# The order of 512-column and 256-column matmuls in the first layer's aggregation

## The chip, the cores and the metric

The kernel runs on one core of a Trainium2 chip. The metric is the device time of one execution in microseconds; the kernel before was timed three times, with a median of 1211.13 us (1209.8 to 1213.26). A separate, profiled execution gave the trace.

## The reference

Two graph layers over 4096 nodes with 256 features. The first multiplies the dense 4096 x 4096 adjacency matrix by the features, applies a 256 x 256 weight with bias and relu, adds the input and normalises. The second is self-attention whose scores get the adjacency matrix added twice, with a residual and a normalisation again. All is fp32.

```
agg = jnp.matmul(adj, x);  out = jnp.matmul(agg, W.T) + b;  x1 = layernorm(x + relu(out))
a = q @ k.T * scale + adj + adj;  out = softmax(a) @ v;  layernorm(x1 + out)
```

## The kernel before, in words

Nodes are cut into 32 tiles of 128. Each fp32 operand is split into a high part (`HI`, rounded to the fp32r type) and the rest (`LO`), and a product is summed from three of the four partial products: HI x HI, HI x LO and LO x HI.

The first layer is reordered as adj @ (x @ W.T). First, Y = x @ W.T is computed and kept split in `rhs_split`, for each of 32 key tiles 512 columns: 256 of HI, then 256 of LO. Then comes the aggregation, function `aggregate` of the TensorE program. For each of 32 output tiles it goes over four chunks (`AC`) of eight key tiles (`JA`). For one key tile it does two matmuls: L470 takes the HI part of the adjacency block as stationary operand and streams all 512 columns, Y's HI and LO, into the whole PSUM bank `o_bank`; L472 takes the LO part of the adjacency block and streams Y's 256 HI columns into the bank's second half, columns 256 to 511. VectorE adds the halves afterwards (L841, L844). So there are 2048 matmuls here, 1024 of each width, each with its own load of a 128 x 128 stationary operand.

The order of the work is written out by hand for each engine, with semaphores between them. At a chunk's start TensorE waits for `a_ready`; at a chunk's end the last 256-column matmul increments `a_used`. SyncE loads the adjacency blocks into `a_raw` (L288), ScalarE rounds them into `a_split` HI (L675), VectorE subtracts for `a_split` LO (in the helper at L802) and increments `a_ready`. `a_split` has two slots of a whole output tile. VectorE works in the order: the sum of tile t (`first_layer`, L841 to L798), then the four LO parts of tile t + 2. GpSimd finishes the normalisation of each tile and stores it.

After the aggregation come projections for the second layer (`project_z`, `project_v`: `three_passes`, L410 to L412) with transposes between them, and then the second layer: scores by `three_passes` in 512-column matmuls into `s_pair`, and `attend` (L577, L579), which has the same pair of matmuls as the aggregation, with `pT_split` as stationary operand and the same shapes. Neither is touched by the change. The outer loop over tiles is a hardware loop of two tiles; inside it all matmuls are written out.

Of the kernel before, what the change touches and what calls it, by code (L numbers as in the profile page):

```python
# [32 lines left out]
N, D, P = 4096, 256, 128  # L33
TILES = N // P
# [6 lines left out]
JA = ACW // P  # L41
# [14 lines left out]
HI, LO = 0, 1  # L56
# [11 lines left out]
def two_layers(nc, xT, x, adjT, adj, w0T, wq, wk, wvT, b0, bq, bk, bv, eye, to_tile_in,  # L68
# [10 lines left out]
    def at(name, shape, dt, offset):  # L79
        return nc.alloc_sbuf_tensor_at(name, shape, dt, offset=offset)  # L80

    rhs_split = at("rhs_split", [P, TILES, 2, D], F32R, R_RHS)
    a_split = at("a_split", [P, 2, AC, 2, ACW], F32R, R_X1T)
# [64 lines left out]
    with ExitStack() as ctx:  # L148
        def psum(name):
            return ctx.enter_context(nc.psum_tensor(name, [P, BANK], F32))  # L150
# [7 lines left out]
        o_bank = [psum(f"o_bank{i}")[:, :] for i in range(2)]  # L158
# [248 lines left out]
        def _(pe):  # L407
# [52 lines left out]
            def aggregate(t, slot, again, chunks=range(AC), first=False):  # L460
                if again:
                    pe.wait_ge(agg_read, t - 1)
                for c in chunks:
                    if first:
                        pe.wait_ge(y_ready, 2 * GROUPS * (c + 1) // AC)
                    pe.wait_ge(a_ready, AC * t + c + 1)
                    for j in range(JA):
                        jt = c * JA + j
                        cols = slice(j * P, (j + 1) * P)
                        pe.matmul(o_bank[slot][:, :], a_split[:, slot, c, HI, cols], rhs_split[:, jt, :, :],  # L470
                                  start=(jt == 0), stop=False)
                        done = pe.matmul(o_bank[slot][:, D:2 * D], a_split[:, slot, c, LO, cols],  # L472
                                         rhs_split[:, jt, HI, :], start=False, stop=(jt == TILES - 1))
                    done.then_inc(a_used, 1)

            aggregate(0, 0, False, first=True)
            aggregate(1, 1, False)
            with pe.Fori(1, TILES // 2 - 1) as i:
                aggregate(2 * i, 0, True)
                aggregate(2 * i + 1, 1, True)  # L480
# [778 lines left out]
```

## Time and profile before

| | us |
|---|---|
| median of three runs | 1211.13 |
| the profiled execution itself | 1211.37 |
| its span, first to last instruction | 1209.7 |
| busy: TensorE matmul / its weight load | 1176.3 / 1003.1 |
| busy: VectorE / GpSimd / ScalarE | 813.1 / 600.5 / 496.4 |
| chain that ended last: TensorE's share | 90% |
| of it L470 and L472 (aggregation) | 20% + 10% |
| of it L577 and L579 (attention times values) | 18% + 9% |

The span is what the profiler saw between instructions; the execution itself took 1.67 us more. A matmul's row gives a start, and an end that is modelled; consecutive rows of one engine overlap in the timeline, so the pace of a stretch is read from one start to the next, not from the durations. "PE" is the matmul, "PEld" the load of its stationary operand, which runs beside the matmul before it.

### The profile page before, as it was taken

What the parts mean: (1) busy time and instruction counts of PE and PEld (TensorE: products, weight loads), DVE (VectorE), ACT (ScalarE), POOL (GpSimd) and SP (SyncE); (2) the same over time, 40 slices, a digit from 0 to 9 for tenths busy, and PEclk for the clock granted to TensorE, in tenths of its full rate; (3) what the DMA queues carried; (4) which work ended last, traced back from release to release, by engine and by line L of the source; (5) the groups of instructions that cost most, each with busy time, mean ns of one, the idle gap of its engine ahead of it and who ended that gap; (6) DMA issues with size and microseconds to landing.
All of it is one profiled execution on the core that took longest, in us unless ns stands there. A gap on an engine that the chain in (4) does not pass through costs nothing.

```text
span 1209.7 us, 22226 instructions
## 1 busy us (share of the span) xinstructions
PE 1176.3 (97%) x6266; PEld 1003.1 (83%) x6266; DVE 813.1 (67%) x1384; ACT 496.4 (41%) x741; POOL 600.5 (50%) x1086
## 2 busy tenths in 40 slices
PE   7999999999999999899999999999999999999985
PEld 7888888888888887788888888888888888888874
DVE  6666566566565685767767767767767767767764
ACT  6534334333332572343343343343343343343351
POOL 0277777777777530343443443443444443444443
PEclk9999999999999999899999999999999999999997
DMA  8666766766765588789889988889789789788882
GB/s 257 219 217 213 232 208 219 232 212 217 232 213 172 150 245 227 189 206 210 210 198 218 209 199 220 205 205 214 205 209 217 198 210 211 203 213 209 203 169 48
DMA packets 153000, 249.33 MB, mean 206 GB/s; under 512 B 16560, under 2 KB 111536, under 8 KB 152976
## 3 DMA queue, kind: packets, MB, share of 16 engines
q1 hardware_dynamic: 148416, 236.58, 74.1%
q0 software_dynamic: 4560, 12.46, 3.2%
q8 instruction: 12, 0.20, 0.1%
q14 instruction: 12, 0.10, 0.0%
HBM read 160.89 MB, written 20.97 MB: 150 GB/s over the span
## 4 chain that ended last, share of the span: by engine, by line
PE 90%; DMA 2%; DVE 2%; issue 2%; ACT 1%; POOL 1%; SPq 1%; ACTq 0%; DVEq 0%; POOLq 0%
PE o_bank L470 20%; PE o_bank L577 18%; PE s_pair L410 11%; PE s_pair L412 11%; PE s_pair L411 11%; PE o_bank L472 10%; PE o_bank L579 9%; ACT z_raw L707 1%; DMA dealt<-scores 1%; DMA z_tile<-z_scratch 1%; SPq L364 0%; DMA adj_ring<-in_adj 0%; DMA x_raw<-in_xT 0%; DVE pT L954 0%; DVE pT_split L802 0%
## 5 line engine op out<-in xcount | busy, mean ns | idle before, releaser
L577 PE MATMUL o_bank<-rhs_split,pT_split 128*128 128x512 f32 x1024 | 365.2, 395 | 9.6 <-DVE pT_split L802 6.1
L470 PE MATMUL o_bank<-rhs_split,a_split 128*128 128x512 f32 x1024 | 362.1, 399 | 0.0
L1170 POOL TENSOR_TENSOR pT_split<-pT,pT_split 128x512 fp32r<-128x512 f32 x126 | 163.4, 1297 | 372.3 <-ACT pT_split L749 371.5
L579 PE MATMUL o_bank<-rhs_split,pT_split 128*128 128x256 f32 x1024 | 288.5, 282 | 0.0
L472 PE MATMUL o_bank<-rhs_split,a_split 128*128 128x256 f32 x1024 | 287.6, 281 | 0.0
L749 ACT ACTIVATE pT_split<-pT 128x512 fp32r<-128x512 f32 x252 | 145.5, 624 | 324.9 <-DVE pT L954 324.1
L577 PEld LDWEIGHTS o_bank<-rhs_split,pT_split 128*128 128x128 f32 x1024 | 193.4, 189 | 54.6 <-POOL pT_split L1170 8.6
L470 PEld LDWEIGHTS o_bank<-rhs_split,a_split 128*128 128x128 f32 x1024 | 192.4, 188 | 47.8
L675 ACT ACTIVATE a_split<-a_raw 128x1024 fp32r<-128x1024 f32 x128 | 135.5, 1061 | 212.7 <-DMA a_raw<-in_adjT 175.4
L802 DVE TENSOR_TENSOR pT_split<-pT,pT_split 128x512 fp32r<-128x512 f32 x126 | 128.8, 1022 | 118.8 <-ACT pT_split L749 118.8
L410 PE MATMUL s_pair<-x1T_split,z_tile 128*128 128x512 f32 x512 | 207.0, 404 | 0.2 <-DMA z_tile<-z_scratch 0.2
L412 PE MATMUL s_pair<-x1T_split,z_tile 128*128 128x512 f32 x512 | 204.3, 399 | 0.0
L411 PE MATMUL s_pair<-x1T_split,z_tile 128*128 128x512 f32 x512 | 204.1, 399 | 0.0
L579 PEld LDWEIGHTS o_bank<-rhs_split,pT_split 128*128 128x128 f32 x1024 | 195.3, 191 | 5.8
L954 DVE STREAM_TRANSPOSE pT<-dealt 128x1024 f32<-128x1024 f32 x126 | 156.5, 1242 | 63.9 <-DMA dealt<-scores 59.1
L472 PEld LDWEIGHTS o_bank<-rhs_split,a_split 128*128 128x128 f32 x1024 | 193.4, 189 | 0.0
L742 ACT ACTIVATE scores<-scores,exp_bias 128x1024 f32<-128x1024 f32 x128 | 145.8, 1141 | 110.3 <-DVE exp_bias L947 110.3
L932 DVE CUSTOM_DVE_ANT_0 scores<-s_pair,adj_ring 128x1024 f32<-128x1024 f32 x128 | 155.8, 1217 | 15.0 <-DMA adj_ring<-in_adj 7.2
L802 DVE TENSOR_TENSOR a_split<-a_raw,a_split 128x1024 fp32r<-128x1024 f32 x128 | 148.5, 1220 | 2.0 <-ACT a_split L675 2.0
L412 PEld LDWEIGHTS s_pair<-x1T_split,z_tile 128*128 128x128 f32 x512 | 96.3, 188 | 24.7
L410 PEld LDWEIGHTS s_pair<-x1T_split,z_tile 128*128 128x128 f32 x512 | 96.4, 188 | 22.9 <-issue 0.5
L411 PEld LDWEIGHTS s_pair<-x1T_split,z_tile 128*128 128x128 f32 x512 | 96.7, 189 | 19.0
(111 smaller groups left out, 1079.5 us busy)
## 6 DMA issues: line engine op xcount, KB each, us to landing
a_raw<-in_adjT SPq DMA_DIRECT2D x128, 512.0 KB, 6.0
adj_ring<-in_adj SPq DMA_DIRECT2D x128, 512.0 KB, 5.2
dealt<-scores SPq DMA_DIRECT2D x512, 128.0 KB, 4.0
z_scratch<-z_stage SPq DMA_DIRECT2D x32, 256.0 KB, 3.3
z_tile<-z_scratch SPq DMA_DIRECT2D x32, 256.0 KB, 3.7
x_raw<-in_xT SPq DMA_DIRECT2D x8, 512.0 KB, 4.3
resid<-in_x SPq DMA_DIRECT2D x32, 128.0 KB, 2.3
x_scratch<-normed POOLq DMA_DIRECT2D x32, 128.0 KB, 2.2
```

The lines of the kernel that those rows point to most:

```text
L410: pe.matmul(bank, left(HI), right(HI), start=first, stop=False)
L411: pe.matmul(bank, left(HI), right(LO), start=False, stop=False)
L412: return pe.matmul(bank, left(LO), right(HI), start=False, stop=last)
L470: pe.matmul(o_bank[slot][:, :], a_split[:, slot, c, HI, cols], rhs_split[:, jt, :, :], start=(jt == 0), stop=False)
L472: done = pe.matmul(o_bank[slot][:, D:2 * D], a_split[:, slot, c, LO, cols], rhs_split[:, jt, HI, :], start=False, stop=(jt == TILES - 1))
L577: pe.matmul(o_bank[slot][:, :], pT_split[:, piece % 4, HI, k, :], rhs_split[:, jt, :, :], start=(jt == 0), stop=False)
L579: done = pe.matmul(o_bank[slot][:, D:2 * D], pT_split[:, piece % 4, LO, k, :], rhs_split[:, jt, HI, :], start=False, stop=(jt == TILES - 1))
L742: act.activation(s, s, ACT.Exp, bias=exp_bias[:, slot, :], scale=2.0, accum_out=row_sum_of[:, slot, c:c + 1]).then_inc(p_ready, 1)
L802: return dve.tensor_tensor(out, whole, hi.bitcast(F32), ALU.subtract)
L932: dve.tensor_tensor_reduce(out=scores[:, slot, c * SCW:(c + 1) * SCW], in0=s_pair[c % 2].rearrange("p b n -> p (b n)"), in1=adj_ring[:, c ...
L954: dve.transpose(turned[:, :, :].rearrange("p w (q i) -> p q w i", q=QUADS), dealt[:, c % DR].rearrange("p q (w i) -> p q w i", i=S)).then_ ...
L1170: pool.tensor_tensor(pT_split[:, PP * c % 4, LO], turned[:, 0:GT], pT_split[:, PP * c % 4, HI].bitcast(F32), ALU.subtract).then_inc(pT_lo_ ...
```

## The change

The aggregation's inner loop goes over key tiles in twos. For such a two, TensorE first issues both 512-column matmuls (now L473), then both 256-column ones (now L476). The number of matmuls, their operands, widths, banks and the loads of stationary operands are as before; so are the waits and the increments, at the first and the last matmul of a chunk, and the `start` and `stop` flags fall on the first and the last matmul of a tile as before.

```diff
-                    for j in range(JA):
-                        jt = c * JA + j
-                        cols = slice(j * P, (j + 1) * P)
-                        pe.matmul(o_bank[slot][:, :], a_split[:, slot, c, HI, cols], rhs_split[:, jt, :, :],
-                                  start=(jt == 0), stop=False)
-                        done = pe.matmul(o_bank[slot][:, D:2 * D], a_split[:, slot, c, LO, cols],
-                                         rhs_split[:, jt, HI, :], start=False, stop=(jt == TILES - 1))
+                    for j in range(0, JA, 2):
+                        for part in (HI, LO):
+                            for jj in (j, j + 1):
+                                jt = c * JA + jj
+                                cols = slice(jj * P, (jj + 1) * P)
+                                if part == HI:
+                                    pe.matmul(o_bank[slot][:, :], a_split[:, slot, c, HI, cols],
+                                              rhs_split[:, jt, :, :], start=(jt == 0), stop=False)
+                                else:
+                                    done = pe.matmul(o_bank[slot][:, D:2 * D], a_split[:, slot, c, LO, cols],
+                                                     rhs_split[:, jt, HI, :], start=False, stop=(jt == TILES - 1))
                     done.then_inc(a_used, 1)
```

TensorE at the start of the aggregation, before; `o_bank` is the PSUM bank written, `rhs_split` the streamed operand, `a_split` the stationary one, and the last numbers are partitions and columns.

```order
L444 MATMUL t_bank<-bq_col,bk_col 128x1 x2
L470 MATMUL o_bank<-rhs_split,a_split 128x512 [waits a_ready,y_ready]
L472 MATMUL o_bank<-rhs_split,a_split 128x256
L470 MATMUL o_bank<-rhs_split,a_split 128x512
L472 MATMUL o_bank<-rhs_split,a_split 128x256
```

The same place now.

```order
L444 MATMUL t_bank<-bq_col,bk_col 128x1 x2
L473 MATMUL o_bank<-rhs_split,a_split 128x512 [waits a_ready,y_ready]
L473 MATMUL o_bank<-rhs_split,a_split 128x512
L476 MATMUL o_bank<-rhs_split,a_split 128x256 x2
L473 MATMUL o_bank<-rhs_split,a_split 128x512 x2
L476 MATMUL o_bank<-rhs_split,a_split 128x256 x2
```

The second 512-column matmul has moved ahead of the first 256-column one, and the rhythm has a length of four matmuls in place of two.

TensorE where one chunk ends and the next begins, before.

```order
L470 MATMUL o_bank<-rhs_split,a_split 128x512
L472 MATMUL o_bank<-rhs_split,a_split 128x256
L470 MATMUL o_bank<-rhs_split,a_split 128x512 [waits a_ready,y_ready]
L472 MATMUL o_bank<-rhs_split,a_split 128x256
L470 MATMUL o_bank<-rhs_split,a_split 128x512
```

The same place now.

```order
L473 MATMUL o_bank<-rhs_split,a_split 128x512 x2
L476 MATMUL o_bank<-rhs_split,a_split 128x256 x2
L473 MATMUL o_bank<-rhs_split,a_split 128x512 [waits a_ready,y_ready]
L473 MATMUL o_bank<-rhs_split,a_split 128x512
```

A chunk still ends in a 256-column matmul and the next begins with a 512-column one; a chunk of 16 matmuls holds four of the new rhythm. No other engine's work is moved.

## Rows read from the trace of the kernel before

**Rows 1.** The page's head: span, busy time, granted clock in 40 slices.
```profile
span 1209.7 us, 22226 instructions
...
PE 1176.3 (97%) x6266; PEld 1003.1 (83%) x6266; DVE 813.1 (67%) x1384; ACT 496.4 (41%) x741; POOL 600.5 (50%) x1086
...
PEclk9999999999999999899999999999999999999997
```

**Rows 2.** Groups by line, 60 to 380 us, TensorE: count, busy us, mean ns, idle.
```profile
L470 PE MATMUL o_bank<-rhs_split,a_split 128*128 128x512 f32 x907 | 320.5, 399 | 0.0
L472 PE MATMUL o_bank<-rhs_split,a_split 128*128 128x256 f32 x906 | 254.5, 281 | 0.0
```

**Rows 3.** Busy us by window (count): PE, PEld, DVE, ACT, POOL, clock, DMA, GB/s.
```profile
47.76:375.66 327.90, 327.90 (x1858) 284.46 (x1857) 201.37 (x348) 122.05 (x115) 251.01 (x461) 1.00 0.67 218
206.06:217.36 11.30, 11.30 (x67) 9.81 (x65) 6.95 (x12) 3.90 (x4) 8.70 (x17) 1.00 0.69 224
```

**Rows 4.** Timeline of TensorE, first layer: start us, duration us.
```profile
206.06 0.40 PE L470 MATMUL o_bank<-rhs_split,a_split 128*128 128x512 f32 x1
206.30 0.28 PE L472 MATMUL o_bank<-rhs_split,a_split 128*128 128x256 f32 x1
206.41 0.40 PE L470 MATMUL o_bank<-rhs_split,a_split 128*128 128x512 f32 x1
206.64 0.28 PE L472 MATMUL o_bank<-rhs_split,a_split 128*128 128x256 f32 x1
...
207.12 0.40 PE L470 MATMUL o_bank<-rhs_split,a_split 128*128 128x512 f32 x1
```

**Rows 5.** The same in the second layer, after scores and near the end.
```profile
501.25 0.39 PE L577 MATMUL o_bank<-rhs_split,pT_split 128*128 128x512 f32 x1
501.48 0.28 PE L579 MATMUL o_bank<-rhs_split,pT_split 128*128 128x256 f32 x1
501.59 0.39 PE L577 MATMUL o_bank<-rhs_split,pT_split 128*128 128x512 f32 x1
...
503.67 0.39 PE L577 MATMUL o_bank<-rhs_split,pT_split 128*128 128x512 f32 x1
...
1168.27 0.40 PE L577 MATMUL o_bank<-rhs_split,pT_split 128*128 128x512 f32 x1
...
1170.39 0.40 PE L577 MATMUL o_bank<-rhs_split,pT_split 128*128 128x512 f32 x1
```

**Rows 6.** The same: 512-column matmuls in a row, projection between the layers.
```profile
430.22 0.39 PE L410 MATMUL s_pair<-x1T_split,w_split 128*128 128x512 f32 x1
...
431.36 0.39 PE L412 MATMUL s_pair<-x1T_split,w_split 128*128 128x512 f32 x1
...
450.53 0.40 PE L411 MATMUL o_bank<-x1T_split,w_split 128*128 128x512 f32 x1
...
452.84 0.39 PE L412 MATMUL o_bank<-x1T_split,w_split 128*128 128x512 f32 x1
```

**Rows 7.** The same: scores, 512-column matmuls in a row.
```profile
499.83 0.40 PE L410 MATMUL s_pair<-x1T_split,z_tile 128*128 128x512 f32 x1
...
501.01 0.40 PE L412 MATMUL s_pair<-x1T_split,z_tile 128*128 128x512 f32 x1
```

**Rows 8.** The same: 256-column matmuls in a row.
```profile
20.07 0.28 PE L412 MATMUL s_pair<-w_split,xT_split 128*128 128x256 f32 x1
...
22.95 0.28 PE L412 MATMUL s_pair<-w_split,xT_split 128*128 128x256 f32 x1
```

**Rows 9.** Timeline of VectorE: low parts of two tiles and the sum between.
```profile
197.69 4.63 DVE L802 TENSOR_TENSOR a_split<-a_raw,a_split 128x1024 fp32r<-128x1024 f32 x4
206.26 0.42 DVE L841 TENSOR_TENSOR acc<-o_bank,b_all 128x256 f32<-128x256 f32 x1 [3.94 <-PE o_bank L472]
...
209.02 4.63 DVE L802 TENSOR_TENSOR a_split<-a_raw,a_split 128x1024 fp32r<-128x1024 f32 x4
```

## Prediction: what the change does to the time

> **What bounds the kernel now.** I read the head of the page first. The span is 1209.7 us and TensorE is busy in 97% of it; no other engine passes 67%, and the granted clock stands at its top digit in nearly every slice [rows 1]. Next I read the groups by line for TensorE in the middle of the aggregation: both lines have 0.0 us of idle time before them [rows 2]. So in this stage TensorE never waits for data, and what a matmul costs is what the stage costs. Durations don't tell that cost: the rows say 399 and 281 ns on average [rows 2], 680 ns for a pair, and yet pairs follow each other much faster, since rows overlap. The view for it is busy time by window. From 47.76 to 375.66 us, 327.90 us, TensorE is busy throughout at a granted clock of 1.00, its upper level of 2.4 GHz, and 1858 matmuls lie in it; two of these only touch its ends, which leaves 928 pairs [rows 3]. 327.90 / 928 is 353.3 ns for one 512-column and one 256-column matmul. Over the 1024 pairs of the aggregation that is 361.8 us, 30% of the span. This is the number that the change can move.
>
> The timeline shows how the 353.3 ns are made up. The pace isn't even: the first interval is 0.24 us, then 0.11, 0.23 and 0.12, and three pairs take from 206.06 to 207.12, 1.06 us, or 353 ns each [rows 4]. The kernel has the same pair of shapes in the second layer. There, behind the scores, seven pairs take from 501.25 to 503.67, 2.42 us or 346 ns each, while near the end six pairs take from 1168.27 to 1170.39, 2.12 us or 353 ns each [rows 5]. So the same line, with the same operands' shapes and the clock at its top, has two paces. Alternation can run at 346 ns and the aggregation doesn't: it carries about 7 ns per pair, 7.2 us in 1024 pairs, that isn't owed to the columns.
>
> **The change, part by part.** Nothing is added or removed: 2048 matmuls and 2048 loads of stationary operands stay, with the same waits. What changes is which width follows which. In four matmuls there were two intervals from 512 to 256 columns and two from 256 to 512. Now there is one of each, one from 512 to 512 and one from 256 to 256. The trace has all of these elsewhere.
>
> 512 to 512: in the projection between the layers five intervals take from 430.22 to 431.36, 1.14 us or 228 ns each; in another piece of it ten take from 450.53 to 452.84, 2.31 us or 231 ns each [rows 6]. In the scores it is five in 1.18 us, 236 ns each [rows 7], but there the streamed operand is gathered in pieces of 32 elements; the aggregation streams 512 elements in one piece, as the projection does, so I take 228.
>
> 256 to 256: 24 intervals take from 20.07 to 22.95, 2.88 us, exactly 120 ns each [rows 8]. I take 120.
>
> One change from 512 to 256 and back: it costs what a pair costs now, 346 ns by the better pace and 353.3 by the aggregation's own. Which pace holds when each change of width is followed by a repeat, no row shows. The bounds are these two, and as the slow pace belongs to a steady alternation that is now broken half of the time, I take the middle, 349.7.
>
> The sum for four matmuls is 228 + 120 + 349.7 = 697.7 ns, against 2 x 353.3 = 706.6 now. The gain is 8.9 ns, and there are 512 such fours: 4.6 us. The bounds of this case are 228 + 120 + 346 = 694 (gain 12.6 ns, 6.5 us) and 231 + 120 + 353.3 = 704.3 (gain 2.3 ns, 1.2 us).
>
> What lies beside it: nothing covers the gain, since no wait stands in the stage. I looked at what comes late next. VectorE's four low parts for one tile start at 209.02 and end at 213.65; they were released by the sum of the tile before the one that TensorE has just begun, at 206.26, and TensorE comes to them a tile later, at 206.06 + 11.30 = 217.36 [rows 3, 9]. The first of the four is ready by about 209.02 + 4.63 / 4, 210.2, so it is 7.1 us early. A tile that is 0.14 us shorter (4.6 us / 32) leaves that margin standing, and since the chain of loads, rounding and subtraction is released by TensorE's own progress, it moves along. In one tile's 11.30 us GpSimd is busy 8.70 and VectorE 6.95, and the DMA engines 0.69 of it [rows 3], so none becomes the bound at 11.16. The wait at a chunk's start and the increment at its end cost nothing now and are at the same places. In a chunk the last matmul is the same, so `a_used` is no later in the order. After the aggregation everything shifts by the same time; nothing there depends on an absolute time, and its matmuls keep their order. Thus the span goes from 1209.7 to 1205.1 and the profiled execution from 1211.37 to 1206.8. The median of the runs shown is 0.24 us under that execution, so on it the forecast is 1206.5 us.
>
> A rule bears on this from the other side. The stationary operand of the second 256-column matmul is now loaded beside the first, a short one, and there is no long matmul between two short ones to make up for a late load. In the trace short ones in a row keep 120 ns without a drift [rows 8], so such a load fits. The Trainium skill, page "TensorE: Matmul & The Clock Gate", section "LDWEIGHTS (loading the stationary operand)", gives columns / 1.2 ns for a load, which is 107 ns for 128 columns as an estimate, and by that the load would fit too, with little left.
>
> **The rivals.** First, order doesn't matter: each matmul costs what its width costs and a share of overhead, whoever stands before it. For it speaks that the counts don't change and that the slow pace in the second layer returned by itself [rows 5], so it may return in any order. Against it speaks that the very same pair takes 346 or 353 ns, which no sum by width alone can give. Then four matmuls stay at 706.6 and the time at 1211.1. The Trainium skill has this rule on the page named, section "Back-to-back issue gap": columns / 2.4 + 2.5 ns for each matmul, whatever is before it. Its figures would make a pair 325 ns as an estimate; the trace does not agree with the size [rows 3], but the independence of order would give no change.
>
> Second, slower: repeats settle at a slow pace. Two long matmuls in a row may take what they take in the scores, 236 ns [rows 7], or the longest interval of the aggregation, 240 [rows 4], and the two changes of width then don't fall under that either: 2 x 236 + 2 x 120 = 712 (5.4 ns more, 2.8 us in 512 fours) up to 2 x 240 + 2 x 120 = 720 (13.4 ns more, 6.9 us). In the middle that is 4.9 us, a time of 1216.0. It decides from the point where the four intervals pass 706.6 + 7 ns, since that makes 3.6 us. For it: the aggregation now sits at a slow pace though nothing forces it to, and a new rhythm has its own. Against: the projection's long repeats of the same access don't stay at 236 [rows 6].
>
> Third, a larger gain: every interval is at its shortest. 512 to 512 at 228, 512 to 256 at 230 as behind the scores (501.25 to 501.48), and twice 115, the mean of what short intervals read there and in the aggregation (0.11 and 0.12) [rows 4, 5]: 688 ns, 18.6 less, 9.5 us, a time of 1201.6. Against it: short ones in a row read 120, not 115 [rows 8].
>
> **How the numbers follow.** The forecast has a chance of 0.45, with a range of its own from 1204.6 to 1210.0; no change 0.25; slower 0.19; the larger gain 0.11. About 0.3%, 3.6 us, is what a measurement of this kernel can tell from no change. The forecast lies beyond it with most of its weight but not its upper part, 0.35 of 0.45; with the larger gain that makes 0.46 for faster. The slower case passes it with 0.13 of its 0.19, so slower is 0.13, and 0.41 is left for the same. The range for 8 in 10 reaches from 1202.5, which leaves out most of the large gain, to 1214.5, which takes in the lower part of the slower case.
>
> **What would show it.** In the changed kernel's trace, a window over the middle of the aggregation gives the mean of four matmuls: about 698 ns by the forecast (16 fours make a tile, 11.16 us in place of 11.30), 706.6 if order doesn't matter, 712 and more in the slower case. The timeline gives the four intervals apart: the repeats should read 0.23 and 0.12. A wait of L473 for a VectorE or DMA row in that stage would break the step on the supply. If the stages behind the aggregation change their length by more than a microsecond, the gain was measured in the wrong place; and if the two repeats read as foretold but the changes of width don't, the middle that I took between two paces was the wrong step.

## The result and the profile after

The changed kernel takes 1207.39 us in the median of 21 runs (1204.78 to 1212.79) against 1211.31 us for the kernel before, timed in turn with it in 21 runs (1206.08 to 1214.85). The medians lie 3.9 us apart. The ratio is 0.9964, with a 95% interval from 0.9954 to 0.9974: by it the kernel is 4.4 us faster, between 3.1 and 5.6.

The head of the page of the changed kernel, to be read beside [rows 1]: span, busy time, granted clock.

```profile
span 1208.1 us, 22226 instructions
...
PE 1172.8 (97%) x6266; PEld 999.5 (83%) x6266; DVE 810.7 (67%) x1384; ACT 496.5 (41%) x741; POOL 600.5 (50%) x1086
...
PEclk9999999999999999999999999999999999999997
```

The span is 1.6 us shorter and TensorE busy 3.5 us less; the granted clock over the span is 0.992 in both. Next the groups by line of TensorE in the middle of the aggregation (count, busy us, mean ns, idle before), beside [rows 2].

```profile
L473 PE MATMUL o_bank<-rhs_split,a_split 128*128 128x512 f32 x920 | 288.9, 395 | 0.0
L476 PE MATMUL o_bank<-rhs_split,a_split 128*128 128x256 f32 x920 | 180.7, 278 | 0.0
```

The idle time is still 0.0. The busy sums of the groups, 288.9 and 180.7, fell because such a sum counts an overlap once: before, a 512-column row of 399 ns began every 353 ns and the group covered the whole window; now two stand together and a stretch without any follows, and the two rows of each pair of 256-column matmuls overlap. The sums say nothing of the pace. That is in busy time by window (us, then busy and count of PE, PEld, DVE, ACT, POOL, then clock, DMA share, GB/s), over 29 tiles and over one, beside [rows 3].

```profile
47.07:370.32 323.25, 323.25 (x1859) 282.04 (x1857) 201.45 (x348) 122.09 (x115) 250.86 (x461) 1.00 0.68 221
203.12:214.26 11.14, 11.14 (x66) 9.72 (x65) 6.95 (x12) 4.25 (x4) 8.70 (x17) 1.00 0.66 215
```

323.25 us for the 29 tiles in place of 327.90, at the same clock. 29 tiles are 464 fours of matmuls, so four take 696.7 ns, where it was 706.7. Over 512 fours that is 5.1 us. One tile takes 11.14 us in place of 11.30. The timeline of TensorE at that tile's start (start us, duration us) shows the new rhythm, beside [rows 4].

```profile
203.12 0.62 PE L473 MATMUL o_bank<-rhs_split,a_split 128*128 128x512 f32 x2
203.58 0.40 PE L476 MATMUL o_bank<-rhs_split,a_split 128*128 128x256 f32 x2
203.81 0.63 PE L473 MATMUL o_bank<-rhs_split,a_split 128*128 128x512 f32 x2
...
204.51 0.40 PE L473 MATMUL o_bank<-rhs_split,a_split 128*128 128x512 f32 x1
```

Two equal matmuls are merged into one row. From 203.12 to 203.81 and on to 204.51, four take 0.69 and 0.70 us. The second of each two shows when the view begins after the first has ended:

```profile
203.35 0.39 PE L473 MATMUL o_bank<-rhs_split,a_split 128*128 128x512 f32 x1
...
203.69 0.28 PE L476 MATMUL o_bank<-rhs_split,a_split 128*128 128x256 f32 x1
```

So the repeat of a 512-column matmul comes after 0.23 us (203.12 to 203.35) and that of a 256-column one after 0.11 (203.58 to 203.69). From all start times of the stage the means are 233 ns and 115 ns, and the two changes of width together take 349 ns. The pattern of the intervals repeats after eight matmuls, from 203.12 to 204.51: 1.39 us.

The supply, in the timeline of VectorE, beside [rows 9]:

```profile
194.91 4.63 DVE L806 TENSOR_TENSOR a_split<-a_raw,a_split 128x1024 fp32r<-128x1024 f32 x4
203.32 0.42 DVE L845 TENSOR_TENSOR acc<-o_bank,b_all 128x256 f32<-128x256 f32 x1 [3.77 <-PE o_bank L476]
...
206.09 4.63 DVE L806 TENSOR_TENSOR a_split<-a_raw,a_split 128x1024 fp32r<-128x1024 f32 x4
```

The four low parts end at 210.72 and the first, at about 207.2, is ready 7.0 us ahead of TensorE's use at 214.26. That margin was 7.1.

### The profile page after: what moved, and what is told of

Its sections match the earlier page's. It is cut to its first block, busy times and chain, and to the rows that moved or that the text cites. A ratio compares the mean times of both kernels' runs of the same rounds, so it can differ in the third digit from the quotient of the medians.

```text
span 1208.1 us, 22226 instructions
## 1 busy us (share of the span) xinstructions
PE 1172.8 (97%) x6266; PEld 999.5 (83%) x6266; DVE 810.7 (67%) x1384; ACT 496.5 (41%) x741; POOL 600.5 (50%) x1086
## 4 chain that ended last, share of the span: by engine, by line
PE 55%; DVE 1%; issue 1%; POOL 1%; DMA 0%; ACT 0%; SPq 0%; ACTq 0%; DVEq 0%; POOLq 0%
PE o_bank L581 18%; PE o_bank L583 9%; PE s_pair L410 9%; PE s_pair L412 9%; PE s_pair L411 9%; DVE pT_split L806 0%; DMA dealt<-scores 0%; POOL pT_split L1174 0%; PE t_bank L569 0%; ACT pT_split L753 0%; DVE pT L958 0%; DVE scores L936 0%; SPq L364 0%; POOL normed L1119 0%; DVE pT_last L958 0%
## 5 line engine op out<-in xcount | busy, mean ns | idle before, releaser
L473 PE MATMUL o_bank<-rhs_split,a_split 128*128 128x512 f32 x1024 | 321.7, 395 | 0.0
L476 PEld LDWEIGHTS o_bank<-rhs_split,a_split 128*128 128x128 f32 x1024 | 192.4, 188 | 45.5
L476 PE MATMUL o_bank<-rhs_split,a_split 128*128 128x256 f32 x1024 | 201.2, 278 | 0.0
L473 PEld LDWEIGHTS o_bank<-rhs_split,a_split 128*128 128x128 f32 x1024 | 155.9, 189 | 0.0
```

## Experiments

Two of these kernels leave out nearly all of the computation, as their expectations say; all others compute the whole.

**Paces with nothing else at work.** Each section is a string of matmuls from the aggregation's own operands:

```diff
+PATTERNS = ["1111" + "LS" * 48, "LS" * 48, "G" * 12 + "LS" * 48, "B" * 12 + "LS" * 48, "LLSS" * 24,
+            "G" * 12 + "LLSS" * 24, "LLLLSSSS" * 12, ("L" * 8 + "S" * 8) * 5, "L" * 64, "S" * 64,
+            "G" * 48, "M" * 64, "LB" * 48]
```

> Leaves out everything but the product that fills the streamed operand and the split of two adjacency tiles; then TensorE alone runs 13 sections of matmuls from the aggregation's operands, each after a short pause, while no other engine and no DMA works. L is the 512-column matmul, S the 256-column one, G a 512-column one gathered in pieces of 32 columns, B a 256-column one into another PSUM bank, M one of 384 columns. Theory 'rhythm' (the pace belongs to TensorE alone and depends on the order and on what came before): alternation L S is at 353 ns a pair after the four 1-column matmuls and after a plain pause, and at 346 to 347 after twelve G; the order L L S S is at 696 to 697 ns for four. Rival 'contention' (the 7 ns a pair come from the reads and writes of the other engines and the DMAs, and a new order only dodges them): every alternation is at 346 to 347 and L L S S at 693. Rival 'same bank' (the next matmul waits for sums just written to the same columns): L S at 353, but L B at 347 or less. Under all of them L alone should be 227 to 233 and S alone 120, as in the kernel before.

Busy time by window over the last matmuls of nine of the sections; each window runs from one matmul's start to the start of the 48th after it (the 24th in the G section, window 223.67:229.35). VectorE, ScalarE and GpSimd stand at 0.00 and the DMA engines at 0.00 to 0.01.

```profile
75.86:84.18 8.32, 8.32 (x49) 7.34 (x48) 0.00 (x0) 0.00 (x0) 0.00 (x0) 1.00 0.00 0
96.20:104.68 8.48, 8.48 (x49) 7.36 (x48) 0.00 (x0) 0.00 (x0) 0.00 (x0) 1.00 0.01 2
132.89:141.25 8.36, 8.36 (x50) 7.29 (x49) 0.00 (x0) 0.00 (x0) 0.00 (x0) 1.00 0.00 0
170.66:179.08 8.42, 8.42 (x51) 7.36 (x49) 0.00 (x0) 0.00 (x0) 0.00 (x0) 1.00 0.00 0
198.02:208.90 10.88, 10.88 (x50) 9.02 (x48) 0.00 (x0) 0.00 (x0) 0.00 (x0) 1.00 0.00 0
211.64:217.40 5.76, 5.76 (x51) 5.76 (x49) 0.00 (x0) 0.00 (x0) 0.00 (x0) 1.00 0.01 3
223.67:229.35 5.68, 5.68 (x25) 4.52 (x24) 0.00 (x0) 0.00 (x0) 0.00 (x0) 1.00 0.00 0
232.91:241.23 8.32, 8.32 (x49) 8.32 (x49) 0.00 (x0) 0.00 (x0) 0.00 (x0) 1.00 0.00 0
250.48:258.96 8.48, 8.48 (x50) 7.36 (x48) 0.00 (x0) 0.00 (x0) 0.00 (x0) 1.00 0.00 0
```

| window | section | ns for one L and one S, or as said |
|---|---|---|
| 75.86 | L S after a plain pause | 8.32 / 24 = 346.7 |
| 96.20 | L S after twelve G | 353.3 |
| 132.89 | L L S S | 348.3 (four: 696.7) |
| 170.66 | groups of 4 | 350.8 |
| 198.02, 211.64 | L alone, S alone | 226.7 and 120.0 each, 346.7 for both |
| 223.67 | G alone | 236.7 each |
| 232.91 | 384 columns alone | 173.3 each |
| 250.48 | L S, with S into another bank | 353.3 |

Groups of 8 were at 349.2 ns a pair, L L S S behind twelve G at 348.3, L S behind the 1-column matmuls at 346.7, and L S behind twelve 256-column ones at 353.3. The contention theory has fallen: with all other engines still, both paces of alternation are there, and L L S S has to 0.1 ns the pace it has in the whole kernel. The same-bank theory has fallen with the last row: with S in another bank the slow pace is there all the same. Of the rhythm theory the core held, two paces and a fixed one for twos, but its details came out the other way round: slow behind G, where 346 was expected, and fast behind the 1-column matmuls and after a plain pause, where 353 was.

**Larger groups.**

```diff
+def in_groups(size, n):
+    return [(part, j) for first in range(0, n, size) for part in (HI, LO) for j in range(first, first + size)]
-                    for j in range(JA):
+                    for part, j in in_groups(4, JA):      # in_groups(8, JA) in the second kernel
```

> The aggregation in groups of four 512-column matmuls and four 256-column ones. If each repeat of a width costs what the repeats in the changed kernel cost (233 and 115 ns) and each change of width as there (349 for both), eight matmuls take 3 x 233 + 3 x 115 + 349 = 1393 ns, as now in twos: 5 us under the kernel before, 1206 us. If repeats settle, 512 at 227 and 256 at 120, eight take 3 x 227 + 3 x 120 + 347 = 1388: 1205 us. If the slow pace comes back in longer repeats (236 and 120), 1417 ns and the kernel before's time, 1211 us.

> The aggregation in groups of eight 512-column matmuls and eight 256-column ones, one pair of groups a chunk. Repeats at 233 and 115 give 16 matmuls in 7 x 233 + 7 x 115 + 349 = 2785 ns, the same pace as in twos, 1206 us. Settled repeats at 227 and 120 give 2776, 1205 us. Slow repeats at 236 and 120 give 2842 ns, 1212.5 us.

Groups of four: 1209.15 us, ratio 0.9984 (0.9965 to 1.0003), no difference that can be told. Groups of eight: 1208.06 us, ratio 0.9972 (0.9956 to 0.9987), faster than before. In their traces the 29 tiles took 325.57 and 324.03 us, or 350.8 and 349.2 ns a pair, exactly what the sections gave. Eight matmuls in fours took 1403 ns where 1393, 1388 or 1417 had been expected, and 16 in eights 2793 where 2785, 2776 or 2842 had: none of the three sums came out in either.

Why fours are worse than twos shows when the intervals are sorted by the width of the matmul that begins them (means over the 29 tiles; the kernel before had 236.6 and 116.8).

| order | begun by 512 columns, ns | begun by 256, ns |
|---|---|---|
| twos | 233.1 | 115.2 |
| fours | 232.3 | 118.5 |
| eights | 230.1 | 119.1 |
| long runs of one width (sections) | 226.7 | 120.0 |

In the groups of eight the short matmuls begin with an interval of 114 ns and are at 120 from about the third on; the long ones need five intervals (234, 236, 228, 232, 231 ns, then 227) to reach their lowest pace. So a longer group loses on the short matmuls first and wins on the long ones only late.

**The same order in the second layer.** The aggregation as changed, and `attend` issued by `in_groups(2, GT)`.

> The changed aggregation, and the same order in attention times values, whose alternation behind the scores already has the better pace of 346.5 ns a pair. Theory 'rhythm': twos have their own pace of 348.3 a pair, so the second layer loses up to 1.8 ns on some 850 pairs, 1.5 us, and gains 5 ns on the 100 or so pairs near the end; net 1207 to 1209, within 1.5 us of the changed kernel. Rival 'twos are cheaper wherever they stand': the second layer gains as the first did, 5 us more, 1202 us.

1207.62 us, ratio 0.9972 (0.9959 to 0.9985): no better than with the aggregation alone. From the first score of the second layer to the first score of the thirtieth tile it took 653.1 us, against 651.1 and 650.9 in the two profiles of the kernel before and 651.6, 650.1 and 650.1 in the three of the changed kernel. The loss expected was up to 1.5 us; these read 1.5 to 3.0. Where alternation already runs at its better pace, twos give nothing: their own pace is 1.6 ns a pair above it. The rival, that twos are cheaper wherever they stand, has fallen.

**What decides between the two paces.**

```diff
+PATTERNS = [*["LS" * 24] * 8, "LL" + "LS" * 24, "LLL" + "LS" * 24, "LLLL" + "LS" * 24,
+            *["B" * 12 + "LS" * n + "LLSS" + "LS" * 24 for n in (9, 10, 11)],
+            ("LLSS" + "LS" * 6) * 5, "LLLSSS" * 12, ("L" * 16 + "S" * 16) * 3, ("L" * 32 + "S" * 32) * 3]
```

> Leaves out the same as the first kernel of paces, with other sections, each after a short pause: eight times the plain alternation of 24 pairs; the alternation behind two, three and four 512-column matmuls; the slow alternation (behind twelve 256-column ones) interrupted once by L L S S after 9, 10 and 11 pairs; chunks of L L S S and then six alternating pairs; groups of 3, 16 and 32. Theory 'the entry decides': alternation has two steady rhythms, 346.7 and 353.3 ns a pair, and keeps the one in which it begins, so the eight equal sections agree or fall into both, the preludes change which one comes, and nothing lies between. Groups of n pairs cost n x 346.7 ns plus a fixed 17 to 20 ns for n of 3 and more: 352.5 a pair for 3, 347.9 for 16, 347.3 for 32. Rival 'the first sections were accidents of one run': the paces scatter between 346 and 354, and groups of 16 and 32 stay near 349 as groups of 8 did.

Windows over the last 24 intervals of the second plain section, of those behind two L (128.37) and four L (148.13), and of the three with one swap after 9, 10 and 11 pairs (162.56, 177.27, 192.41); then 60 intervals of groups of 3, 64 of groups of 16 and 128 of groups of 32.

```profile
63.57:67.81 4.24, 4.24 (x25) 3.68 (x24) 0.00 (x0) 0.00 (x0) 0.00 (x0) 1.00 0.00 0
128.37:132.53 4.16, 4.16 (x26) 3.64 (x24) 0.00 (x0) 0.00 (x0) 0.00 (x0) 1.00 0.00 0
148.13:152.37 4.24, 4.24 (x25) 3.67 (x24) 0.00 (x0) 0.00 (x0) 0.00 (x0) 1.00 0.01 4
162.56:166.72 4.16, 4.16 (x25) 3.63 (x24) 0.00 (x0) 0.00 (x0) 0.00 (x0) 1.00 0.00 0
177.27:181.43 4.16, 4.16 (x25) 3.64 (x24) 0.00 (x0) 0.00 (x0) 0.00 (x0) 1.00 0.00 0
192.41:196.65 4.24, 4.24 (x26) 3.67 (x24) 0.00 (x0) 0.00 (x0) 0.00 (x0) 1.00 0.02 4
214.15:224.65 10.50, 10.50 (x63) 9.20 (x61) 0.00 (x0) 0.00 (x0) 0.00 (x0) 1.00 0.01 2
230.97:242.10 11.13, 11.13 (x66) 9.83 (x65) 0.00 (x0) 0.00 (x0) 0.00 (x0) 1.00 0.00 0
253.93:276.16 22.23, 22.23 (x130) 19.69 (x129) 0.00 (x0) 0.00 (x0) 0.00 (x0) 1.00 0.00 1
```

4.24 us for twelve pairs is 353.3 ns, 4.16 is 346.7, and no section of plain alternation lies between. All eight plain sections were slow, where the one after a plain pause in the first kernel had been fast; behind two or three L alternation was fast, behind four slow; and one single L L S S turned the slow rhythm into the fast one after 9 and after 10 pairs and not after 11. Groups of 3, 16 and 32 took 10.50 / 30 = 350.0, 11.13 / 32 = 347.8 and 22.23 / 64 = 347.3 ns a pair. I had expected 352.5 for threes, which was wrong. Set against n pairs at 346.7 ns, a group costs 3 ns more for two, 10 for three, 17 for four and 18 to 22 for 8, 16 and 32.

The section with one L L S S before every six alternating pairs shows that a swap can also lose the fast rhythm. Its second and third stretch of eight pairs:

```profile
200.28:203.09 2.81, 2.81 (x18) 2.44 (x17) 0.00 (x0) 0.00 (x0) 0.00 (x0) 1.00 0.00 0
203.09:205.87 2.78, 2.78 (x18) 2.43 (x17) 0.00 (x0) 0.00 (x0) 0.00 (x0) 1.00 0.00 0
```

By the start times the six pairs behind the second swap beat in threes, 353 ns a pair, those behind the third take 346.7. The fourth stretch is slow again and the fifth fast: from the second on, each swap turned the rhythm that it met into the other.

How little decides is seen in how two equal sections began, the slow one here (TensorE, start us, duration us)

```profile
59.34 0.51 PE L325 MATMUL o_bank<-rhs_split,a_split 128*128 128x512 f32 x1 [0.45 <-DVE acc L418]
59.68 0.28 PE L327 MATMUL o_bank<-rhs_split,a_split 128*128 128x256 f32 x1
```

and the fast one of the first kernel of sections:

```profile
67.55 0.50 PE L327 MATMUL o_bank<-rhs_split,a_split 128*128 128x512 f32 x1 [0.45 <-DVE acc L420]
67.88 0.28 PE L329 MATMUL o_bank<-rhs_split,a_split 128*128 128x256 f32 x1
```

The first interval is 0.34 us in the one and 0.33 in the other (342 and 336 ns by the start times), and from there one goes on at 353.3 and the other at 346.7. This goes for these sections alone: in the last one of the table, with S into another bank, 341 ns led to the slow rhythm, behind two L 343 ns to the fast one.

**One swap in 1024 pairs.** The two kernels that test this in the whole program. `after` is 4 in the one and 3 in the other; only the first chunk of the first tile is touched.

```diff
+def kicked(after, once):
+    order = in_groups(1, JA)
+    return order[:2 * after] + [(HI, after), (HI, after + 1), (LO, after), (LO, after + 1)
+                                ] + order[2 * after + 4:] if once else order
-                    for j in range(JA):
+                    for part, j in kicked(4, first and c == 0):
```

> The order of the kernel before throughout, but for one place: in the first chunk of the first tile, after four alternating pairs, the next two pairs are issued as L L S S once. Of 1024 pairs 1022 keep their order. In the kernel of sections one such group threw the slow alternation into the fast rhythm when it came after 9 or 10 pairs (the group where an interval of 232 ns or 240 ns was due) and not after 11 (236 due). In the kernel before, 232 is due after the fourth pair. Theory 'the entry decides, and the rhythm lasts': all the rest of the aggregation runs at 346.7 ns a pair, 355 us in place of 362.7, a time some 6.8 us under the kernel before, 1204 us, under the changed kernel too. Rival 'the order itself is what counts': one group in 512 changes nothing, 353.3 and 1211 us. Second rival 'relapse': the fast rhythm is lost where other engines' reads and writes disturb it, and the tiles read 346.7 at first and 353.3 later.

> The same with the one group a pair earlier, after three pairs, where an interval of 236 ns is due. If the phase at which the rhythm is interrupted decides, as in the kernel of sections, this stays at 353.3 ns a pair and 1211 us, though its order differs from the run above by the place of one group alone. If any interruption helps, it is at 346.7 as well.

TensorE's timeline around the swap, after four pairs (start us, duration us):

```profile
36.65 0.63 PE L482 MATMUL o_bank<-rhs_split,a_split 128*128 128x512 f32 x2
37.11 0.39 PE L485 MATMUL o_bank<-rhs_split,a_split 128*128 128x256 f32 x2
37.34 0.40 PE L482 MATMUL o_bank<-rhs_split,a_split 128*128 128x512 f32 x1
...
37.69 0.39 PE L482 MATMUL o_bank<-rhs_split,a_split 128*128 128x512 f32 x1
...
38.03 0.40 PE L482 MATMUL o_bank<-rhs_split,a_split 128*128 128x512 f32 x1
```

and after three:

```profile
37.31 0.62 PE L482 MATMUL o_bank<-rhs_split,a_split 128*128 128x512 f32 x2
37.77 0.40 PE L485 MATMUL o_bank<-rhs_split,a_split 128*128 128x256 f32 x2
38.00 0.40 PE L482 MATMUL o_bank<-rhs_split,a_split 128*128 128x512 f32 x1
...
38.35 0.40 PE L482 MATMUL o_bank<-rhs_split,a_split 128*128 128x512 f32 x1
...
38.71 0.40 PE L482 MATMUL o_bank<-rhs_split,a_split 128*128 128x512 f32 x1
...
39.06 0.40 PE L482 MATMUL o_bank<-rhs_split,a_split 128*128 128x512 f32 x1
```

Behind the swap of the first, two pairs take from 37.34 to 38.03, 0.69 us, and go on so. Behind that of the second, three pairs take from 38.00 to 39.06, 1.06 us, the beat of [rows 4]. The 29 tiles, in the first and then in the second (us, busy and count of PE and so on, as above):

```profile
46.35:368.06 321.71, 321.71 (x1858) 281.22 (x1857) 201.32 (x348) 122.04 (x115) 250.11 (x461) 1.00 0.67 222
```

```profile
47.54:375.43 327.89, 327.89 (x1858) 284.34 (x1857) 201.29 (x348) 121.39 (x115) 250.89 (x461) 1.00 0.67 218
```

321.71 / 928 is 346.7 ns a pair; 327.89 / 928 is 353.3. The times: 1206.16 us, ratio 0.9954 (0.9942 to 0.9967), for the swap after four; 1210.62 us, ratio 0.9989 (0.9969 to 1.0008), for the swap after three. One swap at the right pair gave as much as 512 of them, and one a pair earlier gave nothing, as foretold; the aggregation took 355.9 us from first to last start, 6.8 less than before. The time of 1204 us that was expected wasn't reached; in the profile the part behind the aggregation took 813.1 us, where the kernel before has 810.7. Once entered, the fast rhythm lasted over 1002 pairs, past every `a_ready`, every turn of the hardware loop and the work of the other engines, up to the eight transposes that stand between the two halves of the last tile. The relapse theory has fallen.

Behind those transposes the last 16 pairs enter alternation anew. Twelve of them took, in the kernel before and then in the one with the swap after three:

```profile
394.20:398.44 4.24, 4.24 (x27) 3.68 (x25) 0.54 (x1) 0.23 (x1) 3.61 (x7) 1.00 0.39 124
```

```profile
393.97:398.13 4.16, 4.16 (x27) 3.67 (x26) 0.53 (x1) 0.23 (x1) 3.54 (x7) 1.00 0.40 126
```

That is 353.3 and 346.7 ns a pair behind the same instructions, and the first interval was 314 ns in both by the start times. So its length alone doesn't tell which rhythm comes.

Once more on its own:

> The kernel with the one swap after four pairs, once more on its own. If the entry into the aggregation is the same in each execution, the profile reads 346.7 ns a pair for all tiles again and the time is within 1 us of the 1206.2 us before. If the fast rhythm was luck of that execution, it reads 353.3 or changes between tiles. From the first score of tile 30 to the end: 105 or 107 to 108 us, as in the others; both values have been seen behind either pace of the aggregation (107.6 here the first time and in the run with the swap after three pairs), so no link to the order is expected.

1204.66 us, ratio 0.9946 (0.9926 to 0.9966), and 346.7 ns in all tiles again. The time is 1.5 us under the one of the run above, where no more than 1 had been expected; the aggregation took 355.9 us in both. In both executions profiled the entry was the same.

**All of one width first.** The loop over parts goes outside the chunks, and `a_used` is incremented in the second pass.

```diff
-                for c in chunks:
+                for part in (HI, LO):
+                    for c in chunks:
...
+                        if part == LO:
+                            done.then_inc(a_used, 1)
```

> For each tile all 32 matmuls of 512 columns, then all 32 of 256 columns (the last tile in two pieces of 16). The matmuls' paces alone (227 and 120 ns, 20 ns for the two changes of width) give 11.11 us for a tile in place of 11.30: 6.1 us under the kernel before, 1205.5 us, 1 us under the changed kernel. Rival: a chunk of the adjacency slots now comes free only in the second half of the tile, so rounding by ScalarE starts later and TensorE waits at a tile's start; then waits of the 512-column line appear in the aggregation and the gain is lost, 1211 us or more.

1205.79 us, ratio 0.9958 (0.9941 to 0.9975). The 29 tiles:

```profile
46.19:368.47 322.28, 322.28 (x1858) 285.46 (x1857) 201.35 (x348) 122.27 (x116) 250.07 (x461) 1.00 0.68 222
```

322.28 / 928 is 347.3 ns a pair, as computed, and TensorE had no wait in the stage: the later release of the slots cost nothing. All tiles behind the first took 11.11 us alike; that this order has its pace whatever the entry is likely, since its runs are long enough to settle, but was not tested apart. It and the swap after four beat the kernel before clearly; against the changed kernel (0.9964, 0.9954 to 0.9974) their intervals overlap, and what is shown is the shorter aggregation: 356.5 and 355.9 us from first to last start, against 357.5 and, before, 362.7.

**The same kernels profiled again.**

> The kernel before, profiled once more. If the entry into the aggregation decides its rhythm and the entry is the same in each execution, the aggregation reads 353.3 ns a pair again; if the entry varies from one execution to the next, it may read 346.7 and the span is then some 6.8 us shorter.

> The changed kernel, profiled once more. Its aggregation should read 696.7 ns for four again. The first profile gave 5.1 us less in the aggregation but 2.7 us more in the last tiles of the second layer; if those are scatter of single executions, this span is near 1205.7 us, the median less 1.7; if the change lengthened the end, it is near 1208 again.

> The changed kernel, profiled a third time, for the end of the second layer: from the first score of tile 30 to the end it took 108.0 and 107.1 us in the changed kernel's two profiles, 105.3 and 105.0 in the two of the kernel before, 104.9 in the one with tiles in halves, 107.7 with groups of eight. If the change gives part of its gain back there, this reads 107 to 108 again; if that is scatter, it may read 105.

The kernel before read 353.3 ns again (span 1207.7 us), the changed one 696.7 for four both times (spans 1204.5 and 1204.3 us). The first profile of the changed kernel, at 1208.1, was a long one. It had these waits, the last of which the first profile of the kernel before doesn't have (who waited for whom: total us, times, longest):

```profile
PE o_bank L581 <- DVE pT_split L806: 6.4, 4, 3.9
PE o_bank L581 <- POOL pT_split L1174: 4.3, 1, 4.3
...
PE s_pair L410 <- DVE row_max_of L936: 1.0, 1, 1.0
```

From the first score of the thirtieth tile ("tile 30" in the expectations) to the end it was 108.0, 107.1 and 106.8 us in the changed kernel's profiles and 105.3 and 105.0 in those of the kernel before. The third reading, 106.8, is nearer to what was expected if the change gives part of its gain back than to the 105 of mere scatter. But it was also 107.6 with the swap after three, whose aggregation runs as before; and it was 105.2 with twos in both layers, 104.9 with tiles in halves, 106.2 and 107.7 in groups of four and eight, and 107.6 and 106.1 with the swap after four. So the length of the end doesn't follow from the aggregation's pace. What sets it, and whether the new program text has a part in it, is not settled; such single executions differ by up to 3 us there.

## Why the prediction was right

**The bound.** It held: no wait in the aggregation before or after, and all of the gain in the pace of TensorE's own matmuls. That the supply would follow held too, margin 7.0 us.

**The sum.** It gave 697.7 ns for four, the trace 696.7; 4.6 us, the trace 5.1. But two of its three terms were mis-sized, and their misses cancelled: that the total came within 1 ns is partly luck. The repeat of a 512-column matmul was put at 228 ns from a settled run [rows 6] and took 233; the repeat of a 256-column one was put at 120 [rows 8] and took 115, and the timeline reads 0.23 and 0.11 where 0.23 and 0.12 had been foretold. The first repeat behind a change of width isn't at the pace of a long run: above it for 512 columns, below it for 256. The changes of width, put at 349.7 as the middle of two paces, took 349.1. That number was a choice and not a working, and the reason beside it, that the slow pace belongs to a steady alternation, is half of the matter: steady alternation has the fast pace too, and the one break after three pairs left the slow pace standing.

**What the forecast missed.** It treated an interval as a price of two neighbours. The runs show that the price depends on a state that lasts: the same alternation, same operands, same clock, costs 346.7 or 353.3, and one swap in 1024 pairs set it for the 1002 behind it. [Rows 5] had both paces side by side, and the prediction used them as bounds only. Asked as a question, what is different at the entry, they could have led to a change of one place instead of 512.

**The rivals.** Order does matter, so the first is out. The Trainium skill, "TensorE: Matmul & The Clock Gate", section "Back-to-back issue gap", whose formula the prediction took for this rival's rule, gives columns / 2.4 + 2.5 ns as the gap of a matmul by itself, and says that in a stream of loads and matmuls both set the spacing. For settled runs of one width the traces agree with the form and not with the size: 120.0, 173.3 and 226.7 ns for 256, 384 and 512 columns are columns / 2.4 + 13.3. The slower rival priced repeats at 236 to 240 ns; in groups of four and eight single repeats do reach 236, but others lie at 228, and what made fours worse than twos was the short matmuls, 118.5 ns in place of 115.2. The larger gain, below 346.7 a pair, was seen nowhere.

**Range and the stages behind.** The median, 1207.39, lies in the range, 0.9 us above the number given. The prediction said that a change of the stages behind by more than a microsecond would mean that the gain was measured in the wrong place. From the last start of the aggregation to the end of the span it was 810.7 and 810.1 us in the profiles of the kernel before and 814.7, 811.3 and 811.4 in those of the changed one. So in the first profile the sign was there, and in the other two a change of 0.6 to 1.3 us remains. The gain was measured in the right place all the same, since the aggregation is 5.1 us shorter in all three; but that the stages behind keep their length is not shown. The run with the swap after three has 813.0 us there at the old pace of the aggregation, so it isn't the pace that lengthens them. The 3.9 us between the medians and the aggregation's 5.1 both lie in the interval from 3.1 to 5.6.

## What to carry to other kernels

Where one engine never waits, read its pace from start to start over many instructions and compare stretches with the same shapes: two paces for one pattern can be a gain that needs no more than another rhythm. Try an order in a kernel that has nothing but the engine's instructions: the paces of twos, fours and eights found there held to 0.1 ns in the whole program. Which rhythm plain alternation falls into did not carry over: behind 1-column matmuls it was the fast one there and the slow one here. A single swap that hits a good phase is as fast as any order, but one pair beside it gives nothing, and a further swap can undo it, so an order that has its pace whatever the entry (twos here, behind every entry seen, and probably all of one width first) is the safer choice.

## What the runs showed of the hardware

At the granted clock of 1.00 (2.4 GHz), matmuls of one width in a row, each with its own stationary operand, settle at 120.0, 173.3 and 226.7 ns for 256, 384 and 512 columns, which is columns / 2.4 + 13.3 ns. With the streamed operand gathered in pieces of 32 elements 512 columns take 236.7 ns; that section also writes to another bank, but so do the projection's repeats at 228 [rows 6]. Alternating 512 and 256 columns have two stable rhythms, one with a beat of one or two pairs (346.7 ns a pair) and one with a beat of three (353.3). One swap of two matmuls can turn either into the other, depending on where in the beat it falls. Both are there with all other engines and the DMAs still, and the slow one also where the 256-column matmuls write to another PSUM bank. Which part of TensorE or of its reads keeps the rhythm wasn't tested and stays open, and so does what decides at the entry. The kernel before had a few short executions (down to 1203.3 us, in a median of 1211); that these entered the fast rhythm is possible, but none of them was profiled.
